# Features and values of the pooled centres side by side in 64 columns each, norms along rows

**Profile.** How to read it: one execution, slowest core, us unless ns; L and a number is a source line. 1 busy time by engine, 2 the same in 40 slices (tenths; PEclk the granted TensorE clock), 3 DMA queues, 4 the chain that set the end, 5 groups by cost and what they waited for, 6 DMA issues and landing times.

```text
span 4730.7 us, 68452 instructions
## 1 busy us (share of the span) xinstructions
PE 4592.4 (97%) x23417; PEld 2567.8 (54%) x23417; DVE 3311.3 (70%) x5753; ACT 2408.2 (51%) x4967; POOL 3478.0 (74%) x1538
## 2 busy tenths in 40 slices
PE   7999999999999999999999999999999999999997
PEld 3455555555555555555555555555555555555544
DVE  5877777676777767676776777677777676766773
ACT  2545455455554555545455554544545555455552
POOL 2877777777777777777777777777777777777771
PEclk9999999999999999999999999999999999999998
DMA  3221121212212121112211212112121221212100
GB/s 113 53 65 43 44 72 37 75 37 60 60 46 61 37 79 46 48 55 51 70 48 41 62 49 68 43 48 68 38 74 37 64 56 46 60 37 74 28 22 26
DMA packets 132265, 252.96 MB, mean 53 GB/s; under 512 B 36944, under 2 KB 41552, under 8 KB 131920
## 3 DMA queue, kind: packets, MB, share of 16 engines
q1 hardware_dynamic: 131920, 248.59, 19.6%
HBM read 70.72 MB, written 25.17 MB: 20 GB/s over the span
## 4 chain that ended last, share of the span: by engine, by line
PE 80%; DVE 15%; issue 3%; ACT 1%; POOL 1%; SPq 0%; DMA 0%; ACTq 0%; POOLq 0%; DVEq 0%
PE bank L507 13%; PE bank L735 13%; PE bank L720 12%; PE bank L514 11%; PE bank L520 6%; PE bank L669 6%; DVE mx L976 6%; PE bank L647 5%; PE bank L675 3%; PE bank L687 2%; PE bank L680 2%; PE bank L625 2%; DVE simm L1141 2%; DVE rden L1161 1%; DVE simm L1143 1%
## 5 line engine op out<-in xcount | busy, mean ns | idle before, releaser
L1278 POOL TENSOR_TENSOR psums<-psums,prob 128x1024 f32<-128x1024 f32 x1134 | 2681.2, 2387 | 358.3 <-ACT prob L893 343.1
L976 DVE TENSOR_REDUCE mx<-bank 128x1 f32<-128x512 f32 x3072 | 1983.1, 675 | 609.5 <-PE bank L507 587.5
L893 ACT ACTIVATE prob<-bank 128x512 f32<-128x512 f32 x3072 | 1620.4, 603 | 500.4 <-PE bank L720 493.7
L507 PE MATMUL bank<-ks,qs 96*128 96x512 f32 x3072 | 1372.2, 448 | 32.7 <-DVE mx L976 17.8
L720 PE MATMUL bank<-qs,ks 98*128 98x512 f32 x3072 | 1364.8, 445 | 7.9 <-ACT prob L893 6.1
L1278 POOL TENSOR_TENSOR psums<-prob 128x1024 f32<-128x1024 f32 x192 | 454.4, 2386 | 729.9 <-PE bank L625 656.8
L735 PE MATMUL bank<-prob,vt 128*32 128x512 f32 x6144 | 823.3, 608 | 0.0
L507 PEld LDWEIGHTS bank<-ks,qs 96*128 96x128 f32 x3072 | 586.8, 191 | 388.7 <-DVE mx L976 128.0
L720 PEld LDWEIGHTS bank<-qs,ks 98*128 98x128 f32 x3072 | 585.8, 191 | 288.2 <-issue 100.3
L514 PE MATMUL bank<-xn,wqkv 128*128 128x512 f32 x1152 | 553.5, 618 | 4.8 <-ACT xn L779 3.9
L514 PEld LDWEIGHTS bank<-xn,wqkv 128*128 128x128 f32 x1152 | 214.2, 194 | 285.5 <-issue 264.6
(11 more groups left out here) (115 smaller groups left out, 3500.4 us busy)
## 6 DMA issues: line engine op xcount, KB each, us to landing
ks<-kst SPq DMA_DIRECT2D x576, 128.0 KB, 2.3
qs<-qst SPq DMA_DIRECT2D x1152, 64.0 KB, 2.0
xc<-x SPq DMA_DIRECT2D x75, 512.0 KB, 3.3
xr<-x SPq DMA_DIRECT2D x96, 256.0 KB, 3.2
y<-xr SPq DMA_DIRECT2D x96, 256.0 KB, 2.3
qs<-nmp SPq DMA_DIRECT2D x192, 8.0 KB, 1.9
wqkv<-qkv_t SPq DMA_DIRECT2D x3, 576.0 KB, 8.5
xr<-x SPq DMA_DIRECT2D x3, 512.0 KB, 4.6
```

Source lines behind the costliest of these rows:

```text
L507: return mm(out, qs[0:96, half_buf, h, qt * P:qt * P + P], ks[0:96, buf, h, kh * 512:kh * 512 + 512], start=True, stop=True)
L893: nc.scalar.activation(prob[:, (2 * S + h // 2) % 6, (h % 2) * 512:(h % 2) * 512 + 512], score[(4 * S + h) % 3][:, :], ACT.Exp, scale=SCAL ...
L976: return v.tensor_reduce(mx[:, half, i, m % 2:m % 2 + 1], out[:, :], AX.X, ALU.max)
L1278: nc.gpsimd.tensor_tensor(psums[:, p, :], so_far, prob[:, (2 * S + p) % 6, :], ALU.add).then_inc(sum_done[p], 1)
```

**Timings so far.**

- time, median of 3 runs: 4736.77 us (4732.87 to 4739.38)
- the profiled execution's own time, and its span: 4732.58 us, 4730.7 us
- busy, TensorE matmul (PE): 4592.4 us, 97%
- busy, TensorE weight load (PEld): 2567.8 us, 54%
- busy, VectorE (DVE): 3311.3 us, 70%
- busy, ScalarE (ACT): 2408.2 us, 51%
- busy, GpSimd (POOL): 3478.0 us, 74%
- granted TensorE clock, mean: 0.99

**Computes.**

```python
v = einsum(x, Wv) + bv;  f = einsum(x, Wf) + bf          # 1x1 convolutions, x is group-normed
centers = adaptive_avg_pool(f, 4, 4)                     # 16 centres for each quarter and head
vc      = adaptive_avg_pool(v, 4, 4)
cen_n = cen / maximum(norm(cen, axis=-1), 1e-12)
tok_n = tok / maximum(norm(tok, axis=-1), 1e-12)
sim = sigmoid(beta + alpha * einsum("bmc,bnc->bmn", cen_n, tok_n))
sim = sim * one_hot(argmax(sim, axis=1))
agg = (einsum("bmn,bnc->bmc", sim, v2) + vc) / (sim.sum(-1, keepdims=True) + 1.0)
out = einsum("bmn,bmc->bnc", sim, agg)                   # then projected by Wp, plus bp
```

**Change tried.**

`cenT` and `cn` are gone. `vc` now makes two products from the same pooled input `pxs`: the values into partitions 0 to 63 of its bank, the features of the centres into 64 to 127, three accumulation steps each, alternating. ScalarE copies the values, VectorE then adds the bias `bf` (loaded once in 64 rows) to the features and owns the bank. The centres lie one to a row, so ScalarE squares them in one activation, VectorE sums by head along the row (`centre_norm`), and GpSimd takes the power -0.5 and multiplies the centres by it. `cb` transposes the finished rows, and `use` no longer scales in PSUM. Two extras move: the squares come at step 15, and `xn1` of quarter 0 one step earlier, to 14.

```diff
@@ -33,8 +33,8 @@
 
 
 
-VECTOR = ("max", "nm", "qk", "gs1", "gs2", "hs1", "hs2", "proj", "cn", "cb", "nrm", "num", "agg", "MT", "outa", "outb", "bw")
-SCALAR = ("den", "va", "vb", "v8", "vc", "cenT", "fa", "fb", "fc", "v", "sT", "aT", "bT")
+VECTOR = ("max", "nm", "qk", "gs1", "gs2", "hs1", "hs2", "proj", "vc", "cb", "nrm", "num", "agg", "MT", "outa", "outb", "bw")
+SCALAR = ("den", "va", "vb", "v8", "fa", "fb", "fc", "v", "sT", "aT", "bT")
 
 MAX0, MAX1 = 5, 13
 NUM_AT = (20, 26, 32, 38)
@@ -71,7 +71,7 @@
 def tail_work(S):
 
     out = [("proj", i) for i in range(6) if i + 2 == S]
-    fixed = {1: ("den 5",), 9: ("hs1 0",), 12: ("hs2 0",), 14: ("fa 0", "fb 0", "fc 0", "cenT 0", "vc 0"), 15: ("cn 0", "nrm 0"),
+    fixed = {1: ("den 5",), 9: ("hs1 0",), 12: ("hs2 0",), 14: ("fa 0", "fb 0", "fc 0", "vc 0"), 15: ("nrm 0",),
              17: ("v 0", "cb 0"), 18: ("v 1",), 19: ("num 0",)}
     out += [(x.split()[0], int(x.split()[1])) for x in fixed.get(S, ())]
     for q in range(1, QUADS + 1):
@@ -85,7 +85,7 @@
 
 def layer1_work(S):
     out = [("proj", i) for i, at in enumerate(PROJ_AT) if at == S]
-    fixed = {9: ("hs1 0",), 12: ("hs2 0",), 14: ("cenT 0", "vc 0"), 16: ("cn 0",), 18: ("cb 0",)}
+    fixed = {9: ("hs1 0",), 12: ("hs2 0",), 14: ("vc 0",), 18: ("cb 0",)}
     out += [(x.split()[0], int(x.split()[1])) for x in fixed.get(S, ())]
     for q, n in enumerate(NUM_AT):
         out += [("fa", q), ("fb", q)] * (S == n - 4) + [("fc", q)] * (S == n - 3) + [("nrm", q)] * (S == n - 2)
@@ -171,7 +171,7 @@
         at[9].append(("moments1", 0))
         at[10] += [("shift1", 0), ("pool", 1)]
         at[12].append(("pool", 2))
-        at[17].append(("centre_row", 0))
+        at[15].append(("centre_norm", 0))
         for q, n in enumerate(NUM_AT):
             at[TAIL_AT + 1 + 6 * q if kind == "tail" else n + 2] += [("sim", (q, i)) for i in range(3)]
             at[TAIL_AT + 1 + 6 * q if kind == "tail" else n + 3] += [("sim", (q, i)) for i in range(3, 6)]
@@ -182,6 +182,7 @@
     at = [[] for _ in range(SPAN)]
     if kind != "first":
         at[14 if kind == "tail" else 13].append(("pooled", 0))
+        at[15].append(("centre_sq", 0))
         for q, n in enumerate(NUM_AT):
             at[TAIL_AT + 6 * q - (q > 0) if kind == "tail" else n + 1].append(("sim_exp", q))
     if kind in ("first", "full"):
@@ -189,7 +190,7 @@
             at[n].append(("norm0", (k, half)))
     if kind != "first":
         for q, n in enumerate(NUM_AT):
-            at[(13, 21, 27, 33)[q] if kind == "tail" else n - (6 if q == 1 else 5)] += [("xn1", (q, k)) for k in range(KC)]
+            at[(13, 21, 27, 33)[q] if kind == "tail" else n - (6 if q < 2 else 5)] += [("xn1", (q, k)) for k in range(KC)]
     return at
 
 
@@ -309,12 +310,13 @@
         sqt = sb("sqt", [P, KC, QT])
         two = sb("two", [P, 2 * C])
         mts, agg = two[:, 0:C], two[:, C:C + FW]
-        crow = two[0:64, C:2 * C]
-        cent = sb("cent", [P, KC, 64])[:, :, :]
-        aggt = cent[0:FW, 0:2, :].rearrange("p k n -> p (k n)")
+        LOWER, UPPER = slice(0, 64), slice(64, 128)
+        centre = two[UPPER, C:2 * C]
+        centre_sq = bdc[UPPER, 0, 0:C]
+        aggt = sb("aggt", [FW, P])[:, :]
         simt = sb("simt", [P, QT])
-        csqt = simt[:, 0:192].rearrange("p (k m) -> p k m", k=KC)
-        vcx = sb("vcx", [64, FOURS, FW + 1])
+        vc_bf = sb("vc_bf", [P, FOURS, FW + 1])
+        vcx, bf_row = vc_bf[LOWER, :, :], vc_bf[UPPER, :, 0:FW]
         mx = sb("mx", [P, 2, 16, 2])
         nmx = sb("nmx", [P, 16])
         nmp = sb("nmp", [P, KC, P], f32r)
@@ -326,7 +328,8 @@
         sc0 = sb("sc0", [P, KC, 2])
         sc1 = sb("sc1", [P, KC, 2])
         scp = sb("scp", [P, KC])
-        cn2 = sb("cn2", [64, 2, HEADS1])
+        cn2 = sb("cn2", [P, 2, HEADS1])
+        norm_least = sb("norm_least", [P, HEADS1, 2])
         nsq = sb("nsq", [P, 8, HEADS1])
         rn = sb("rn", [P, 8, HEADS1])
         mw = sb("mw", [P, 16])
@@ -366,8 +369,10 @@
         xn1_ready = sem("xn1_ready")
         pool_ready = sem("pool_ready")
         pxn_ready = sem("pxn_ready")
+        vc_copied = sem("vc_copied")
+        centre_ready, centre_sq_ready, cn_ready = sem("centre_ready"), sem("centre_sq_ready"), sem("cn_ready")
         crn_ready = sem("crn_ready")
-        crow_ready = sem("crow_ready")
+        centre_row_ready = sem("centre_row_ready")
         bd_ready = sem("bd_ready")
         rn_ready = sem("rn_ready")
         sexp = sem("sexp")
@@ -433,6 +438,7 @@
             for j in range(FOURS):
                 sp.dma_start(agg[32 * j:32 * j + 32, :], bv[FW * j:FW * j + FW].rearrange("(o c) -> o c", o=1)
                              .to_broadcast((32, FW))).then_inc(const_in, 16)
+            sp.dma_start(bf_row, bf.rearrange("(o j c) -> o j c", o=1, j=FOURS).to_broadcast((64, FOURS, FW))).then_inc(const_in, 16)
             sp.dma_start(nalpha, alpha.rearrange("(o c) -> o c", o=1).to_broadcast((P, 1))).then_inc(const_in, 16)
             sp.dma_start(nbeta, beta.rearrange("(o c) -> o c", o=1).to_broadcast((P, 1))).then_inc(const_in, 16)
 
...
@@ -646,23 +652,15 @@
                         for k in range(KC):
                             last = mm(out[:, :], wproj[:, k, oc * P:oc * P + P], ao[:, k, half * 512:half * 512 + 512],
                                       start=(k == 0), stop=(k == KC - 1))
-                    elif kind == "cenT":
+                    elif kind == "cb":
+                        pe.wait_ge(centre_row_ready, win.count1(1, 1))
+                        for k in range(KC):
+                            last = mm(out[:, 64 * k:64 * k + 64], centre[:, k * P:k * P + P], ident[UPPER, UPPER], start=True, stop=True)
+                    elif kind == "vc":
                         pe.wait_ge(pxn_ready, win.count1(1, 1))
-                        for d in range(KC):
-                            for k in range(KC):
-                                last = mm(out[:, 64 * d:64 * d + 64], wf[:, k, d * P:d * P + P], pxs[:, k, :],
-                                          start=(k == 0), stop=(k == KC - 1))
-                    elif kind == "cn":
-                        pe.wait_ge(freed_act, win.freed(win.number(("cenT", 0)))[1])
                         for k in range(KC):
-                            last = mm(out[0:64, 0:HEADS1], csqt[:, k, :], mask_d[:, k, :], start=(k == 0), stop=(k == KC - 1))
-                    elif kind == "cb":
-                        pe.wait_ge(crow_ready, win.count1(1, 1))
-                        for k in range(KC):
-                            last = mm(out[:, 64 * k:64 * k + 64], crow[:, k * P:k * P + P], ident[0:64, 0:64], start=True, stop=True)
-                    elif kind == "vc":
-                        for k in range(KC):
-                            last = mm(out[0:64, 0:C], pxs[:, k, :], wv[:, k, :], start=(k == 0), stop=(k == KC - 1))
+                            mm(out[LOWER, 0:C], pxs[:, k, :], wv[:, k, :], start=(k == 0), stop=(k == KC - 1))
+                            last = mm(out[UPPER, 0:C], pxs[:, k, :], wf[:, k, :], start=(k == 0), stop=(k == KC - 1))
                     elif kind == "v":
                         q, hf = divmod(a, 2)
                         for k in range(KC):
@@ -817,6 +815,10 @@
                         dst = kst[:, 0, a * 512:a * 512 + 512] if a < 2 else qst[:, 0, :]
                         nc.scalar.activation(dst, out[:, :], ACT.Copy).then_inc(qk_hi, 1)
                         return
+                    if kind == "vc":
+                        act.wait_ge(work_ready, win.ready(i))
+                        nc.scalar.activation(vcx[:, :, 0:FW], fours(out[LOWER, 0:C]), ACT.Copy).then_inc(vc_copied, 1)
+                        return
                     if kind not in SCALAR:
                         return
                     act.wait_ge(work_ready, win.ready(i))
@@ -827,13 +829,6 @@
                         ins = nc.scalar.activation(vt0[:, a, 0:2 * P], out[:, 0:2 * P], ACT.Copy)
                     elif kind == "vb":
                         ins = nc.scalar.activation(vt0[:, a, 2 * P:C], out[:, 0:P], ACT.Copy)
-                    elif kind == "vc":
-                        ins = nc.scalar.activation(vcx[:, :, 0:FW], fours(out[0:64, 0:C]), ACT.Copy)
-                    elif kind == "cenT":
-                        for k in range(KC):
-                            c = out[:, 64 * k:64 * k + 64]
-                            nc.scalar.activation(cent[:, k, :], c, ACT.Identity, bias=bf_c[:, k:k + 1])
-                            ins = nc.scalar.activation(csqt[:, k, :], c, ACT.Square, bias=bf_c[:, k:k + 1])
                     elif kind in ("fa", "fb", "fc"):
                         if a == 0 and kind == "fa":
                             act.wait_ge(pxn_ready, win.count1(1, 1))
@@ -861,6 +856,9 @@
                         ins = nc.scalar.activation(xn[:, k, r], xc[:, r], ACT.Identity, bias=sc0[:, k, 1:2], scale=sc0[:, k, 0:1])
                         if half:
```

(35 more changed lines are left out.)

**Effect.** Run time went down by 0.65%.

The changed kernel takes 4702.74 us, median of 6 runs (4699.63 to 4709.07), against 4733.51 us for the kernel before in the same comparison (4731.0 to 4739.38). The ratio is 0.9935, with a 95% interval of 0.9922 to 0.9947: faster by 0.65%, or 31 us. The profiled execution has a span of 4697.8 us.

A forecast was written before the change was run, and what follows sets the result against it. The prediction took TensorE to bound the kernel where the change acts. A gain of 2.4 to 2.7 us a window, about 40 us in all, less 5 us for the hand-over: 4737 - 40 + 5 = 4702 us, range 4682 to 4729 us.

The forecast's parts named there:

- the tail: Last of the 16 windows with centres, without attention work; given no term of its own, gain counted over 16 windows.
- The main cause: Per window, TensorE loses the transposed centre features: 18 matmuls, 2.22 us.
- The norm sums: Per window, TensorE loses the 6 matmuls of the norm sums, 0.52 us.
- The overlap of the halves: Value and feature products on TensorE overlap: 2.2 to 2.5 us for twelve matmuls, against about 4.30 us in a row.
- GpSimd and VectorE: Off the path: GpSimd gains a product, about 1 us, hidden in idle time; VectorE gains about 0.3 us.
- the new hand-over: VectorE waits for ScalarE's copy, then ScalarE for VectorE's sum; 5 us in all taken off the gain.

**Why the prediction was right, and the step in it that missed.**

The prediction was 4702 us, the measured time 4702.74 us. The direction, the mechanism and the size held. One term was put down to the wrong cause, and the tail was priced like the other windows.

**The main cause.** The features of the centres used to take 18 narrow matmul records of TensorE, 2.22 us in each of 16 windows. They now run in the other 64 columns of the array while the values of the centres are made, and cost TensorE nothing that can be read: the item with both halves takes 2.16 us, the values alone took 2.15 us. The step that held the narrow products fell from 7.34 to 5.15 us, in 15 of the 16 windows; the tail is told below. With two of the three feature products left out, that step still took 5.14 us and the kernel 4705.0 us, the time of the changed kernel within its scatter.

**TensorE bounds the kernel there.** The prediction said so, and it is shown from the other side: leaving two thirds of the narrow products out of the kernel before, and nothing else, took its step from 7.34 to 6.00 us and its time from 4732.3 to 4708.0 us. Putting the one moved piece of ScalarE's work back to its old step gave 4702.8 us, so the gain does not come from that move.

**The norm sums.** Their six short matmuls were priced at 0.52 us; their step fell from 6.39 to 5.94 us, 0.45 us. The two gains make 2.64 us a window, inside the 2.4 to 2.7 us that the prediction gave, and 40 us over the 15 windows that hold both attention and centres.

**The overlap of the halves.** The forecast allowed up to 2.5 us for the twelve records, judged by the attention product, whose eight matmuls in four sets of 32 partitions take 1.07 us. The overlap is complete: each feature record starts at most 0.01 us behind a value record. This agrees with the Trainium skill, TensorEngine Tiling, section Key Properties, by which different tiles of the array can load weights and multiply in parallel. The order of issue matters less than was held before the experiment: with all value products issued first, the features began 0.70 us later, then ran alongside, and the item took 2.85 us, not the 4.3 us of twelve records in a row (an estimate, twice the 2.15 us of six).

**GpSimd and VectorE.** The new product on GpSimd takes 0.83 us (forecast about 1 us) and lies in its pause, with 5.09 us idle behind it, as forecast; in the tail it is not hidden. VectorE got about 0.6 us of work more a window (9.3 us over the span), twice the 0.3 us of the estimate, off the path.

**The step that missed.** The prediction took 5 us off the gain for the new hand-over, in which VectorE waits for ScalarE's copy and ScalarE for VectorE's sum. In the windows with attention the hand-over costs nothing that can be read: VectorE does wait 1.69 us for the copy, but the step with the squares is as long as before, 5.99 against 6.00 us, and no other step grew by more than 0.05 us at the full clock. What took part of the gain back there was TensorE's clock. In the 14 full windows it fell to the lower level 14 and 15 times in two executions of the changed kernel, 10 and 10 times in two of the kernel before, and each fall lengthens its window by about 1.65 us. That makes 4 to 5 more falls, 7 to 8 us. The 14 windows together went from 4046.3 and 4046.9 us to 4017.0 and 4018.9 us, a gain of 29 and 28 us, where 14 times 2.64 us would be 37 us.

**The tail.** The forecast counted it among 16 equal windows. It has no attention matmuls to fill TensorE, so the longer chain from ScalarE over VectorE to GpSimd is seen: TensorE waits 1.98 us for GpSimd's new product, and the stretch from the first scaled input to the first use of the similarities takes 21.7 and 20.3 us in the two executions, after 19.5 and 19.4 us before, at a granted clock of 0.75 and 0.80 after 0.88 and 0.89. The tail gained nothing there, and how much of its loss is the wait and how much the clock was not tried.

**Why the number is so close.** That is in part luck. The forecast was a net gain of 35 us from 4736.77 us, the measured one is 31 us from 4733.51 us. The clock (7 to 8 us) and the tail took back more than the 5 us that the forecast gave to the hand-over, and the start from a time 3 us too high makes up for most of the rest.

**What stays open.** That each fall costs about 1.65 us and how many there are is measured; why the changed kernel has more of them is not. Three kernels with steps of the same length (the changed one, the one with two of the three feature products left out, the one with ScalarE's piece put back) had 13 to 15 in four executions. The one with all value products issued first, whose window is 0.7 us longer, had 11. The kernel before, 2.6 us longer, had 10, but with a third of its narrow products, 1.3 us longer, it had 7, so that the count does not simply rise as the window gets shorter. And the start up to the end of the first window, which holds no centres, took 309.3 and 310.9 us before and 304.7 and 308.3 us after. In both executions of the kernel before the granted clock was 0.50 for 10 us near 250 us, in those of the changed kernel it was not. So a few us of the difference between any two spans are not the dropped matmuls.

**What to carry to other kernels.**

Where TensorE has no gap, a product with a stationary side of 64 columns or fewer leaves half the array free: a product of the same moving length in the other half cost nothing that could be measured here, issued alternately with the first; with all of the first issued ahead of it, it cost 0.69 us. Look for work that is done in many narrow matmuls only because of its layout (18 records of 64 columns here), and ask whether the other layout can ride along, with the transposition done once at the end. Price a window in which TensorE has other work to fill a longer chain and one in which it has none by themselves. Then count the falls of the clock in both traces and compare windows with equal counts before a difference of some us is put down to a wait.

**What the runs showed of the hardware that was not expected.**

- In the trace, matmuls to different halves of the columns do not start strictly in program order. In the kernel with all value products issued first, the first feature record started at 2398.45 us and the fourth value record, issued ahead of it, at 2398.76 us. The Trainium skill, TensorE: Matmul & The Clock Gate, section Part 3: Packing small matmuls — row/col tiling, says that matmuls are strictly first in, first out in start and end; this trace disagrees for the start, and the measurement decides.
- TensorE's clock falls to half while its matmul row shows it as busy throughout: at 1560.00 us after 3.40 us of recorded busy time of 3.40 us. The records just ahead of it were short ones, six of 64 moving columns in 0.88 us and twelve of 8 in 1.40 us. That these bring the fall about was not tried.
- The number of falls in a kernel is nearly the same in two executions (10 and 10, 14 and 15), though the windows that hold them differ in part. The mean granted clock of a whole execution goes with its time also within one kernel: 4699.63 us at 0.988 and 4709.07 us at 0.986 in the changed kernel, 4728.76 us at 0.991 and 4737.77 us at 0.988 in the kernel before.
